# Order of the late-chunk bounce and the token store, and a separate norm chain for the key, in a four-block residual kernel

## The diff under test

In the first group SyncE issues the bounce of the late chunks before the token store, not after it. On GpSimd the key gets its own mean square, power and scaling (normed_key), between the cached keys and the query rotation; the queries' norm and score scale (query_scale) follow the cached values, which now come after the rotation. TensorE turns the key right after the queries instead of after the second early chunk. ScalarE's wait before it overwrites the key's sum of squares goes to the key's own semaphore, and the four semaphores of the masked scores become one that counts.

```diff
@@ -441,7 +442,7 @@
 
             def load_mask(b, u, n=None):
                 if n is not None:
-                    sp.wait_ge(s_s[QH - 1], n - 1)
+                    sp.wait_ge(s_s, (n - 1) * QH)
                 sp.dma_start(row_mask[u][:], mask_rows[one(b)].to_broadcast([P, KEYS])).then_inc(s_rmd[u], 16)
 
             def load_xs(b, u, n):
@@ -497,11 +498,11 @@
                         load_wq(g + 1, 1 - w, (2 * b - 4, 2 * b - 3))
                     load_kv(g, b, b % 2, n)
                     load_mask(b, b % 2, n)
+                    if g > 0:
+                        load_xs(b, b % 2, n)
+                    bounce_late(n - 1)
                     if g == 0:
                         store_xs(b, xs_of[b % 2])
-                    else:
-                        load_xs(b, b % 2, n)
-                    bounce_late(n - 1)
                     if not last and b >= 4:
                         if b == 4:
                             sp.wait_ge(s_wo, g * B + 1)
@@ -611,27 +612,39 @@
                 gp.tensor_tensor(v[u][1][:, 0:KC - 1, :], v_in[u][:], f32(v[u][0][:, 0:KC - 1, :]),
                                  ALU.subtract).then_inc(s_vl, 1)
 
-            def rotate(n):
-                gp.wait_ge(s_qab, n + 1)
-                gp.tensor_tensor(q_rot[:], q_a[:], q_b[:], ALU.add).then_inc(s_qr, 1)
+            def normed_key(n):
                 if not isinstance(n, int):
                     gp.to_reg(n)
                     gp.to_reg(n + 1)
                 form_wait(gp)
+                gp.wait_ge(s_vnh, n + 1)
+                gp.tensor_scalar(meansq[:, QH:], sumsq[:, QH:], 1.0 / D, EPS, ALU.mult, ALU.add).then_inc(s_kms, 1)
+                gp.wait_ge(s_kms, n + 1)
+                if not is_step(n, 0):
+                    gp.wait_ge(s_kr, n)
+                gp.tensor_tensor(rstd[:, QH:], meansq[:, QH:], neg_half[:, QH:], ALU.pow).then_inc(s_kpow, 1)
+                form_wait(gp)
+                gp.wait_ge(s_kpow, n + 1)
+                if not is_step(n, 0):
+                    gp.wait_ge(s_knt, n)
+                gp.wait_ge(s_ks, n + 1)
+                gp.tensor_scalar(k_rot[:], k_sum[:], rstd[:, QH:], 1.0, ALU.mult, ALU.mult).then_inc(s_kr, 1)
+
+            def rotate(n):
+                gp.wait_ge(s_qab, n + 1)
+                gp.tensor_tensor(q_rot[:], q_a[:], q_b[:], ALU.add).then_inc(s_qr, 1)
+
+            def query_scale(n):
+                form_wait(gp)
                 gp.wait_ge(s_sum, n + 1)
-                gp.tensor_scalar(meansq[:], sumsq[:], 1.0 / D, EPS, ALU.mult, ALU.add).then_inc(s_ms, 1)
+                gp.tensor_scalar(meansq[:, 0:QH], sumsq[:, 0:QH], 1.0 / D, EPS, ALU.mult, ALU.add).then_inc(s_ms, 1)
                 gp.wait_ge(s_ms, n + 1)
                 if not is_step(n, 0):
-                    gp.wait_ge(s_kr, n)
-                gp.tensor_tensor(rstd[:], meansq[:], neg_half[:], ALU.pow).then_inc(s_pow, 1)
+                    gp.wait_ge(s_rs, n)
+                gp.tensor_tensor(rstd[:, 0:QH], meansq[:, 0:QH], neg_half[:, 0:QH], ALU.pow).then_inc(s_pow, 1)
                 form_wait(gp)
                 gp.wait_ge(s_pow, n + 1)
                 gp.tensor_scalar(neg_scale[:], rstd[:, 0:QH], -SCALE, 1.0, ALU.mult, ALU.mult).then_inc(s_rs, 1)
-                form_wait(gp)
-                if not is_step(n, 0):
-                    gp.wait_ge(s_knt, n)
-                gp.wait_ge(s_ks, n + 1)
-                gp.tensor_scalar(k_rot[:], k_sum[:], rstd[:, QH:QH + 1], 1.0, ALU.mult, ALU.mult).then_inc(s_kr, 1)
 
             def keys(n):
                 gp.wait_ge(s_kth, n + 1)
@@ -648,9 +661,11 @@
                                      ALU.subtract).then_inc(s_wol, 1)
 
             xs_lo(0, 0, xs0)
+            normed_key(0)
             gp.wait_ge(s_mst, 16)
             rotate(0)
             keys(0)
+            query_scale(0)
             values(0, 0)
             xs_lo(1, 1, xs_of[1])
             split_wo(0, 0, range(QH))
@@ -675,8 +690,10 @@
                 if is_step(n, G * B):
                     return
                 keys(n)
+                normed_key(n)
+                rotate(n)
                 values(n, 1 - u)
-                rotate(n)
+                query_scale(n)
                 if is_step(g, 0) and not (isinstance(b, int) and b >= B - 2):
                     xs_lo(number(gp, i + 2), shifted(b, 2), xs_of[u])
                 split_wo(g + 1, 1 - w, pieces(g, b)[1])
@@ -833,7 +850,7 @@
                 act.wait_ge(s_kv, n + 1)
                 if not is_step(n, 0):
                     act.wait_ge(s_sq, n)
-                    act.wait_ge(s_ms, n)
+                    act.wait_ge(s_kms, n)
                 act.activation(junk[:, QH, :], ps[:, 5, 0:D], ACT.Square, accum_out=sumsq[:, QH:QH + 1])
                 copy(v[u][0][:, KC - 1, :], ps[:, 5, D:2 * D]).then_inc(s_vnh, 1)
@@ -1580,14 +1597,13 @@
                 project_out(1 - w if is_row(b, 0) and not is_step(g, 0) else w)
                 if not last:
                     turn_queries(n)
+                    turn_key(n)
                 pe.wait_ge(s_vl, n)
                 pe.wait_ge(s_vnl, n)
                 attend(0)
                 if last:
                     turn(KC - 1)
                 attend(1)
-                if not last:
-                    turn_key(n)
                 for k in range(2, len(chunks)):
                     ins = attend(k)
                 if last:
```

More of the change, by code:

```diff
@@ L235, in cond_resid_kernel @@
         s_qk = [sem(f"scores{h}") for h in range(QH)]
-        s_s = [sem(f"scores_masked{h}") for h in range(QH)]
+        s_s = sem("scores_masked")
         s_e = sem("exp")
@@ L245, in cond_resid_kernel @@
         s_vnh = sem("v_new_hi")
+        s_kms, s_kpow = sem("k_mean_square"), sem("k_rstd_ready")
         s_pv, s_oth, s_otl = sem("attended"), sem("oT_hi_ready"), sem("oT_lo_ready")
@@ L890, in step @@
                 for h in range(QH):
-                    act.wait_ge(s_s[h], n)
+                    act.wait_ge(s_s, n * QH - (QH - 1 - h))
                     act.activation(prob[:, h, :], prob[:, h, :], ACT.Exp, bias=neg_max[:, h:h + 1], scale=-1.0,
@@ L1220, in masked @@
                         scale=neg_scale[:, h:h + 1], scalar=3e38, op0=ALU.add, op1=ALU.min,
-                        accum_out=neg_max[:, h:h + 1]).then_inc(s_s[h], 1)
+                        accum_out=neg_max[:, h:h + 1]).then_inc(s_s, 1)
                 def inverse(h):
@@ L1540, in step @@
                     if h >= 2:
-                        pe.wait_ge(s_s[h - 2], n)
+                        pe.wait_ge(s_s, n * QH - (QH + 1 - h))
                     for k in range(2):
```

## The computation

```python
q = rmsnorm(x @ Wq.T) * q_norm_w      # 32 query heads of 128
k = rmsnorm(x @ Wk.T) * k_norm_w      # 8 key heads
v = x @ Wv.T                          # 8 value heads
q, k = rope(q, pos), rope(k, pos)
k_all = concat(k_cache[block_table], k)    # 512 + 128 keys
v_all = concat(v_cache[block_table], v)
scores = q @ k_all.T / sqrt(128), masked beyond the cached length
x = x + (softmax(scores) @ v_all) @ Wo.T
```

## Baseline

| | value |
|---|---|
| Time, median of 3 runs | 1425.78 us (1424.45 to 1426.9) |
| Profiled execution, own time | 1426.47 us |
| Profiled execution, span | 1424.8 us |
| Mean granted TensorE clock | 0.979 |
| TensorE matmul busy | 1354.7 us (95%) |
| TensorE weight load busy | 1136.1 us (80%) |
| VectorE busy | 1004.0 us (70%) |
| GpSimd busy | 870.4 us (61%) |
| ScalarE busy | 777.0 us (55%) |

### Profiler output for the unedited kernel

How to read it: one execution, slowest core, us unless ns; L and a number is a source line. 1 busy time by engine, 2 the same in 40 slices (tenths; PEclk the granted TensorE clock), 3 DMA queues, 4 the chain that set the end, 5 groups by cost and what they waited for, 6 DMA issues and landing times.

```text
span 1424.8 us, 23476 instructions
## 1 busy us (share of the span) xinstructions
PE 1354.7 (95%) x7240; PEld 1136.1 (80%) x7240; DVE 1004.0 (70%) x2232; ACT 777.0 (55%) x1561; POOL 870.4 (61%) x969
## 2 busy tenths in 40 slices
PE   8999999877677999999999999999999999999998
PEld 6888877766566888888888888888888888888876
DVE  4544423855456788788888887887888888878876
ACT  4644211443345666666665666666666656665564
POOL 0333245364455776776777687767677776877653
PEclk9999999998879999999999999999999999999999
DMA  8566675042424555565555555555655555545444
GB/s 185 210 220 220 212 268 176 25 143 74 127 76 130 174 153 156 152 186 142 153 174 158 159 147 175 153 157 155 177 147 152 174 160 160 147 129 145 143 163 177
DMA packets 266214, 225.60 MB, mean 158 GB/s; under 512 B 149254, under 2 KB 226183, under 8 KB 262919
## 3 DMA queue, kind: packets, MB, share of 16 engines
q1 hardware_dynamic: 262024, 190.91, 46.4%
q0 software_dynamic: 4096, 33.56, 6.7%
HBM read 185.07 MB, written 72.89 MB: 181 GB/s over the span
## 4 chain that ended last, share of the span: by engine, by line
PE 71%; DVE 10%; issue 6%; POOL 5%; ACT 3%; DMA 2%; SPq 1%; DVEq 0%; POOLq 0%; ACTq 0%
PE ps L1291 21%; PE ps L1293 20%; PE ps L1292 20%; PE ps L1567 4%; POOL rstd L626 2%; DVE prob_turned L1175 2%; PE ps L1477 1%; ACT prob L892 1%; PE ps L1483 1%; DMA prob_rows<-prob_turned 1%; POOL pT_lo L642 1%; PE ps L1313 1%; DMA pT_lo<-prob_rows 1%; POOL q_rot L616 1%; DVE oT_lo L945 1%
## 5 line engine op out<-in xcount | busy, mean ns | idle before, releaser
L892 ACT ACTIVATE prob<-prob,neg_max 128x640 f32<-128x640 f32 x256 | 211.8, 828 | 85.6 <-DVE neg_max L1217 85.5
L1217 DVE CUSTOM_DVE_ANT_0 prob<-ps,row_mask,neg_scale 128x640 f32<-128x640 f32 x256 | 222.6, 882 | 37.5 <-PE ps L1293 33.3
L642 POOL TENSOR_TENSOR pT_lo<-pT_lo,pT_hi 128x1024 fp32r<-128x1024 f32 x63 | 151.8, 2410 | 156.9 <-ACT pT_hi L692 156.9
L673 POOL TENSOR_SCALAR prob<-prob,row_inv 128x640 f32<-128x640 f32 x256 | 201.6, 802 | 53.1 <-DVE row_inv L1225 50.1
L1291 PE MATMUL ps<-pT_hi,v_hi 128*128 128x512 f32 x320 | 140.8, 440 | 42.9 <-POOL pT_lo L642 42.9
L1291 PE MATMUL ps<-kT_hi,qT_hi 128*128 128x320 f32 x512 | 163.6, 320 | 4.1 <-POOL kT_lo L638 1.0
L1293 PE MATMUL ps<-kT_hi,qT_lo 128*128 128x320 f32 x512 | 158.2, 309 | 0.0
L1292 PE MATMUL ps<-kT_lo,qT_hi 128*128 128x320 f32 x512 | 158.2, 309 | 0.0
L591 POOL DMA_DIRECT2D kv_rows<-in_kv x128 | 62.5, 489 | 153.5 <-issue 108.7
L1293 PE MATMUL ps<-pT_hi,v_lo 128*128 128x512 f32 x320 | 129.7, 405 | 0.0
L1292 PE MATMUL ps<-pT_lo,v_hi 128*128 128x512 f32 x320 | 128.8, 403 | 0.0
(11 more groups left out here) (246 smaller groups left out, 3842.9 us busy)
## 6 DMA issues: line engine op xcount, KB each, us to landing
kv_rows<-in_kv POOLq DMA_DIRECT2D x128, 256.0 KB, 4.4
prob_rows<-prob_turned SPq DMA_DIRECT2D x63, 512.0 KB, 2.6
pT_lo<-prob_rows SPq DMA_DIRECT2D x252, 128.0 KB, 2.8
k_in<-kv_rows SPq DMA_DIRECT2D x256, 64.0 KB, 3.0
v_in<-kv_rows SPq DMA_DIRECT2D x64, 256.0 KB, 3.4
wq_in<-in_wq SPq DMA_DIRECT2D x32, 384.0 KB, 4.2
row_mask<-mask_rows SPq DMA_DIRECT2D x64, 160.0 KB, 3.7
w_in<-in_w SPq DMA_DIRECT2D x9, 1024.0 KB, 6.0
```

The lines of the kernel that those rows point to most:

```text
L642: gp.tensor_tensor(late(pTl), f32(late(pTl)), f32(late(pTh)), ALU.subtract).then_inc(s_ll, 1)
L673: gp.tensor_scalar(prob[:, h, :], prob[:, h, :], row_inv[:, h:h + 1], 1.0, ALU.mult, ALU.mult).then_inc(s_pn, 1)
L892: act.activation(prob[:, h, :], prob[:, h, :], ACT.Exp, bias=neg_max[:, h:h + 1], scale=-1.0, accum_out=row_sum[:, h:h + 1]).then_inc(s_e, 1)
L1217: dve.tensor_tensor_reduce(out=prob[:, h, :].rearrange("p (k n) -> p k n", k=2), in0=ps[:, bank:bank + 2, 0:KHALF], in1=row_mask[u][:].rea ...
```

## Forecast, written ahead of the run

Bounds: SyncE's program order, with the bounce behind the token store, in the first head group; TensorE in the steady steps. 1425.8 - 54 - 20 gave about 1352 us, stated as 1354; range 1341 to 1371 us.

## Timing with the edit

New time over old: 0.9407, so faster.

| | before | after |
|---|---|---|
| Time, median | 1425.37 us (4 runs) | 1340.62 us (4 runs, 1339.89 to 1342.77) |
| Ratio | | 0.9407, 95% interval 0.9391 to 0.9423 |
| Profiled execution, own time and span | 1426.47 and 1424.8 us | 1342.77 and 1341.1 us |
| Mean granted TensorE clock | 0.979 | 0.996 |
| GpSimd busy | 870.4 us | 913.4 us |

The kernel is 84.75 us faster.

The account below looks back on a forecast made before the run.

Parts of the forecast that it names:

- the sum: Whole kernel: 1425.8 us less 54 (six stalled first-group steps) and 20 (56 steady steps), about 1352 us.
- the way to a slower kernel that the prediction named: GpSimd before the query rotation: key's chain exceeds its slack, TensorE waits 1.5 us in 63 steps, 1467 us; slower 0.03.
- the low edge: Whole kernel: the fastest time in the predicted range, 1341 us.

## Review

### Why the prediction was right in its main mechanisms and short in its sum

The measured outcome, 1425.4 to 1340.6 us, has one main cause: in the first head group the bounce of the late chunks no longer waits behind the token store. With that order alone changed in the old kernel, it took 1370.96 us against 1426.37, 55.4 of the 84.8 us. The changed kernel with the store put back ahead of the bounce, in which only the key's earlier chain and turn are left to gain, took 1393.1 us, 33.3 us less than the old kernel. The two parts overlap a little: both at once gain 3.9 us less than their sum.

One stalled step in the trace of the old kernel shows the loop (start us, duration us, instruction; brackets: idle before, releaser):

```profile
317.18 1.31 DVE L1175 STREAM_TRANSPOSE prob_turned<-prob 128x512 f32<-128x512 f32 x2 [0.70 <-POOL prob L673]
...
326.14 1.28 POOL L607 TENSOR_TENSOR xs_odd_lo<-xT,xs_odd_hi 128x512 fp32r<-128x512 f32 x1 [1.49 <-ACT xs_odd_hi L692]
...
327.45 0.32 SPq L457 DMA_DIRECT2D xs_rows<-xs_odd_hi  x1
...
328.29 0.46 SPq L434 DMA_DIRECT2D prob_rows<-prob_turned  x1
...
333.02 1.74 SPq L439 DMA_DIRECT2D pT_lo<-prob_rows  x4
...
337.33 1.06 ACT L692 ACTIVATE pT_hi<-pT_lo 128x1024 fp32r<-128x1024 f32 x1 [11.38 <-DMA pT_lo<-prob_rows]
...
338.46 2.35 POOL L642 TENSOR_TENSOR pT_lo<-pT_lo,pT_hi 128x1024 fp32r<-128x1024 f32 x1 [11.04 <-ACT pT_hi L692]
...
340.87 0.80 PE L1291 MATMUL ps<-pT_hi,v_hi 128*128 128x512 f32 x1 [8.51 <-POOL pT_lo L642]
```

- **The stall and its cause.** The prediction said that six steps of the first group took 25.8 us because the bounce stood behind a store that waits for GpSimd's token split, the last work of its step, and that they would fall to about 17 us. The cause holds: six steps fell from 154.6 to 96.9 us, 16.1 us each. In the step above VectorE has turned the late chunks at 318.49 us, but GpSimd starts the token split at 326.14, SyncE issues the store at 327.45, the bounce at 328.29 and the reads back at 333.02; ScalarE takes the data at 337.33 and GpSimd at 338.46, and TensorE goes on at 340.87, having been idle 8.5 us. Only then can it finish the step at whose end the next token split stands. Two readings were off, neither of them a term of the sum. The prediction had the bounce leave 13 to 14 us later than it could, which is how long the store waited; the data of the bounce were ready 9.4 to 10.7 us before its issue in the six steps. And 299.17 us is the key's scaling on GpSimd, not its turn on TensorE (299.60 us); the six steps take 154.6 us by either mark.
- **The size of that part.** 54 us were predicted, 57.7 measured. With only the bounce moved in the old kernel, the six steps gave 55.2 us. The other 2.5 us come with the key's earlier chain and turn, which the prediction counted only in the other 56 steps.
- **The step that failed: 0.35 us a steady step, 20 us in all.** The prediction saw two idles of the weight loads, 0.47 and 0.45 us, before the key's turn and at the next step's first scores, and guessed how much of each the matmul ahead hides. Measured are 0.46 us a step and 25.1 us over 55 steps. With the key scaled early but turned late the steps took 16.14 us, between 16.34 and 15.88: 0.20 us for the first gap and 0.26 us for the second. The old trace held a better price than a guess, in the starts of the matmuls. The lines below show the second gap: from the last matmul of 512 columns ahead of it to the second of 320 columns behind it are 0.65 us, where 0.38 pass when nothing is awaited (0.23 and 0.15). Over the last 55 steps this excess is 0.28 us at the second gap and 0.23 us at the first, 0.51 us together.

```profile
801.37 0.40 PE L1293 MATMUL ps<-pT_hi,v_lo 128*128 128x512 f32 x1
801.41 0.29 DVE L945 TENSOR_TENSOR kT_lo<-ps,kT_hi 128x128 fp32r<-128x128 f32 x1 [0.75 <-ACT kT_hi L692]
...
801.80 0.38 PE L1291 MATMUL ps<-kT_hi,qT_hi 128*128 128x320 f32 x1
...
802.02 0.31 PE L1292 MATMUL ps<-kT_lo,qT_hi 128*128 128x320 f32 x1
```

- **"Issue" was read rightly as a wait for the key.** In the old kernel the weight load behind it (at 801.77 us in this step) started 0.07 or 0.08 us after the key's low part ended in all steps but one. The idle was there still with the key scaled early and turned late, and vanished when the key was turned earlier.
- **GpSimd: the right charge, in part by luck.** The prediction charged nothing for the second power, on the ground of 0.91 us of idle before the rotation and room at the step's end, and put the extra work at 1.5 us a step. No wait came of it, and the work was 0.67 us (870.4 to 913.4 us busy over 64 steps), as a power takes 0.56 us on one column and 1.03 on four, against 1.18 on five. But the idle alone was not enough: with the cached values left ahead of the rotation the changed kernel took 1354.85 us, 14.2 us more. That is the way to a slower kernel that the prediction named. The diff had closed it by moving the values, which the prediction did not count, and its price was 0.22 us a step and not 1.5; the key's chain takes 1.4 us, and not about 2.
- **The range.** The sum lacked 3.7 us in the stalled steps, 5.1 in the steady ones and 0.9 elsewhere, and 2 us were then added to it without a row to rest on. All four push the same way, and the low edge lay 0.4 us above the measured time. Of the 13.4 us that the forecast missed by, the other 1.5 are no part of the mechanism: the medians lie 1.0 us further apart than the two profiled spans, and the median of the old kernel is 0.4 us lower than the one that the sum began with.

The clock had been left out of the sum. In the stalled stretch of the old kernel the granted clock was 0.83 (300 to 455 us), and 0.50 for 4 us right after a wait. With 54 transposes added to each stall of the old kernel, the clock stayed at 1.00 and the kernel took 1420.5 us against 1426.4: 5.9 us of the 55.4, and the other nine tenths are the wait. Because the prediction took whole steps from the timeline, and not the 42.9 us of TensorE's waits for the late chunks that the profile lists, it had this part without naming it.

What stays open: with the store put back in front of the bounce in the changed kernel, the first two stalled steps took 27.0 us and the other four 24.0 to 24.6 us. In those two the reads back went out 5.1 and 4.8 us after the bounce and not 3.2, which accounts for more than half of the difference; no run tells why the bounce was slower there. Nor was the counting semaphore of the masked scores, or ScalarE's wait, run alone: whatever they do stands in the 33.3 us of the key's part.

### What to carry to other kernels

Where an engine issues its DMAs in program order, look for an issue that waits for late work and has an urgent one behind it. Price the stall as the period of the stalled steps against that of the free ones, since the sum of the waits leaves out what the low clock and the dependent engines add. Count an "issue" idle as a wait where the instruction starts a constant few hundredths of a microsecond behind an operation that it depends on, and price it by how much wider than usual the starts of the matmuls around it are: here 0.51 us a step by that measure, 0.46 in the time. When a chain is put ahead in the program of an in-order engine, ask what was moved out of its way: here an idle of 0.9 us did not cover a chain of 1.4 us, and 1.29 us of other work had to go behind.

### What the runs showed of the hardware

- In the old kernel, after an idle of 8.5 us, TensorE's matmuls of 512 columns followed one another every 0.43 us instead of every 0.23, at a granted clock of 0.50 (341 to 345 us). The Trainium skill, TensorE: Matmul & The Clock Gate, Part 1, names 1.2 GHz as the clock of an idle or cold array and 2.4 GHz as that of a warm one; the trace agrees, with 0.50 and 1.00.
- Transposes of a float32 identity, 54 in 6.1 us, kept the granted clock at 1.00 through the stall (329 to 341 us), where it had been 0.72 on average without them (330 to 341 us).
- GpSimd's power took 0.56 us on 128x1, 1.03 us on 128x4 and 1.18 us on 128x5: about 0.16 us a column on top of 0.40 us that do not depend on the width. Splitting one of five columns into one and four raised it from 1.18 to 1.59 us.
